# A recommendation tower: one held table fewer, row buffers per tile, and the second layer moved

### What does this kernel compute?

```python
e = jnp.stack([tbl_0[ids[:, 0]], ..., tbl_25[ids[:, 25]]], axis=1)
combined = jnp.concatenate([dense[:, None, :], e], axis=1)      # 27 vectors of 128
inter = jnp.einsum('bfd,bgd->bfg', combined, combined)
z = inter[:, iu, ju]                                            # the 351 pairs above the diagonal
h = jnp.concatenate([z, dense], axis=1)                         # 479
h = jnp.maximum(h @ W_top1 + b_top1, 0.0)                       # 512
h = jnp.maximum(h @ W_top2 + b_top2, 0.0)                       # 256
y = h @ W_top3
```

### Which lines change?

Eleven tables are held instead of twelve; the twelfth is gathered, so that a tile has 16 row slots instead of 15 (four full groups), and the held units become four pairs and three singles. Each tile has a row buffer of its own, so that a gather waits for the transposes of the same tile a turn earlier. GpSimd no longer waits for the group before to land; it waits for the second gram of the turn before ahead of tile 0's second group, as before, and now also for the first gram ahead of tile 1's last group. The second layer moves ahead of tile 1's last group of transposes.

```diff
-NUM_HOT = 12
+NUM_HOT = 11
...
-    HOT = [[f, f + 1] for f in range(0, NH - 2, 2)] + [[NH - 2], [NH - 1]]
+    HOT = [[f, f + 1] for f in range(0, 8, 2)] + [[f] for f in range(8, NH)]
...
-             + [("layer", "1b")] + TILE1[1:3] + [("dense",)] + TILE1[3:] + [("layer", "2"), ("gram", 1), ("layer", "3")])
+             + [("layer", "1b")] + TILE1[1:3] + [("dense",), ("layer", "2")] + TILE1[3:] + [("gram", 1), ("layer", "3")])
...
-        rows = sb("rows", [P, NR, D])
+        rows = sb("rows", [P, 2, NR, D])
...
         def wait_rows_free(eng, s, t, g):
-            if t == 1:
-                wait_rows(eng, s, 0, g)
-            elif s > 0:
-                wait_rows(eng, s - 1, 1, g)
+            if s > 0:
+                wait_rows(eng, s - 1, t, g)
...
                         wait_rows_free(pool, s, t, g)
-                        if s > 0:
-                            wait_landed(s, t, g)
                         if s > 0 and t == 0 and g == 1:
                             pool.wait_ge(gram_done[1], 2 * s)
+                        if s > 0 and t == 1 and g == NG - 1:
+                            pool.wait_ge(gram_done[1], 2 * s + 1)
...
-                                    out=rows[:, f, :], out_offset=None, in_=tables[f - 1],
+                                    out=rows[:, t, f, :], out_offset=None, in_=tables[f - 1],
```

More of the change, by code:

```diff
@@ L201, in load_dense @@
                 wait_rows_free(sp, s, t, 0)
-                sp.dma_start(rows[:, 0, :], dense[2 * s + t, :, :]).then_inc(dense_in[t], 16)
+                sp.dma_start(rows[:, t, 0, :], dense[2 * s + t, :, :]).then_inc(dense_in[t], 16)
             def wait_gram(s, t):
@@ L252, in _ @@
         def _(pool):
[L253 to L258, removed]
             pool.wait_ge(idx_in, 16)
@@ L492, in transposes @@
                 for m, f in enumerate(GROUPS[g]):
-                    mm = nc.tensor.transpose(psum[:, bank, m * P:(m + 1) * P], rows[:, f, :], ident_sb[:, :])
+                    mm = nc.tensor.transpose(psum[:, bank, m * P:(m + 1) * P], rows[:, t, f, :], ident_sb[:, :])
                 mm.then_inc(rows_done, 1)
```

### What did one profiled run look like?

One profiled execution on the slowest core, in us unless ns is written; L12 is line 12 of the kernel. 1 busy time (PEld: TensorE's weight loads), 2 busy tenths in 40 slices (PEclk: granted clock), 3 DMA queues, 4 the chain that ended last, 5 costly groups with the idle time before them and its releaser, 6 DMA issues.

```text
span 469.8 us, 14516 instructions
## 1 busy us (share of the span) xinstructions
PE 384.9 (82%) x6416; PEld 353.7 (75%) x6416; DVE 280.6 (60%) x190; ACT 160.0 (34%) x271; POOL 221.0 (47%) x228
## 2 busy tenths in 40 slices
PE   1876677697869899798989699798977999797837
PEld 1866576597769898698889598698867898697735
DVE  3999687545539385674795185764773456581210
ACT  2463521133404252225431252225411263134412
POOL 5878136552165525564257525564356523663000
PEclk9999889697997999799999899899997599799979
DMA  7995033210222113211321113311231103211000
GB/s 193 279 271 183 14 97 77 55 42 20 77 64 68 45 32 101 73 45 30 85 80 45 45 31 101 74 45 31 89 80 45 39 24 90 53 46 32 17 16 2
DMA packets 22607, 33.30 MB, mean 71 GB/s; under 512 B 6111, under 2 KB 14943, under 8 KB 22587
## 3 DMA queue, kind: packets, MB, share of 16 engines
q1 hardware_dynamic: 15234, 18.26, 13.9%
q0 software_dynamic: 7168, 14.69, 12.3%
q10 hardware_dynamic: 186, 0.09, 0.1%
HBM read 29.93 MB, written 0.01 MB: 64 GB/s over the span
## 4 chain that ended last, share of the span: by engine, by line
PE 69%; issue 9%; another core or an unknown queue 7%; DVE 7%; ACT 3%; SPq 2%; DMA 2%; ACTq 0%; DVEq 0%
PE psum L478 39%; PE psum L504 10%; PE psum L561 5%; PE psum L493 5%; DVE onehot L297 4%; PE psum L517 3%; PE psum L518 3%; PE psum L519 3%; SPq L183 2%; ACT feats L356 2%; DVE hot_lo L284 2%; DMA lows<-table 1%; PE psum L569 1%; DMA pairs<-gram 1%
## 5 line engine op out<-in xcount | busy, mean ns | idle before, releaser
L272 POOL DMA_INDIRECT rows<-table,idx x224 | 220.8, 986 | 207.7 <-issue 73.3
L297 DVE TENSOR_TENSOR onehot<-ids_b,psum 125x2048 fp32r<-125x2048 int16 x96 | 216.5, 2283 | 63.9 <-remote 46.3
L478 PE MATMUL psum<-onehot,hot_hi 125*128 125x256 f32 x768 | 124.8, 305 | 33.5 <-issue 12.4
L356 ACT ACTIVATE feats<-psum 128x512 f32<-128x512 f32 (+2 forms) x120 | 82.2, 708 | 203.3 <-remote 98.6
L478 PEld LDWEIGHTS psum<-onehot,hot_hi 125*128 125x128 f32 x768 | 108.3, 206 | 44.4 <-issue 35.8
L478 PE MATMUL psum<-onehot,hot_lo 125*128 125x256 f32 x768 | 121.0, 300 | 7.4 <-issue 7.3
L478 PEld LDWEIGHTS psum<-onehot,hot_lo 125*128 125x128 f32 x768 | 108.4, 206 | 11.1 <-issue 9.9
L280 DVE COPY gram<-psum 26x416 f32<-26x416 f32 x64 | 37.4, 584 | 93.7 <-PE psum L504 74.9
L504 PE MATMUL psum<-feats 128*26 128x26 f32 x4096 | 48.6, 196 | 23.0 <-issue 15.2
L504 PEld LDWEIGHTS psum<-feats 128*26 128x26 f32 x4096 | 44.0, 108 | 29.7 <-issue 25.2
L356 ACT ACTIVATE gram<-psum 26x416 f32<-26x416 f32 (+1 forms) x72 | 35.5, 493 | 40.2 <-DMA pairs<-gram 27.6
(11 more groups left out here) (24 smaller groups left out, 118.7 us busy)
## 6 DMA issues: line engine op xcount, KB each, us to landing
lows<-table SPq DMA_DIRECT2D x12, 448.0 KB
ids_b<-hot_ids SPq DMA_DIRECT2D x8, 512.0 KB
rows<-table,idx POOLq DMA_INDIRECT x224, 2.5
ids_b<-hot_ids SPq DMA_DIRECT2D x8, 256.0 KB
rows<-dense SPq DMA_DIRECT2D x16, 64.0 KB
lows<-w SPq DMA_DIRECT2D x1, 1024.0 KB
lows<-table SPq DMA_DIRECT2D x12, 52.0 KB
pairs<-gram SPq DMA_DIRECT2D x16, 39.0 KB
```

The lines of the kernel that those rows point to most:

```text
L272: pool.indirect_dma_start(out=rows[:, f, :], out_offset=None, in_=tables[f - 1], in_offset=bass.IndirectOffsetOnAxis(ap=idx[:, 2 * s + t, ...
L297: nc.vector.tensor_tensor(onehot[f % SLOTS][0:HP_ROWS, :, :], ids_b[0:HP_ROWS, f:f + 1, :].to_broadcast([HP_ROWS, HC, SB]), psum[0:HP_ROWS ...
L356: return nc.scalar.activation(o, x, ACT.Copy)
L478: mm = nc.tensor.matmul(psum[:, bank, m * SB:(m + 1) * SB], part[0:HP_ROWS, f, c, :], onehot[f % SLOTS][0:HP_ROWS, c, :], start=(part is h ...
```

### How long did it take before?

| what | value |
|---|---|
| time, median of 3 runs | 468.41 us (466.84 to 469.0) |
| profiled execution: its time, its span | 471.75 us, 469.8 us |
| TensorE busy | 384.9 us (82% of the span) |
| VectorE, ScalarE, GpSimd busy | 60%, 34%, 47% |
| 96 one-hot compares on VectorE | 216.5 us, mean 2283 ns |
| 224 gathers on GpSimd | 220.8 us, mean 986 ns; 2.5 us from issue to landing; mostly 1.25 us from one to the next |
| 44 ReLUs with bias on ScalarE | 18.4 us, mean 470 ns |
| TensorE waiting for gathered rows | 1.4 us in all, once |
| mean granted TensorE clock | 0.913 |

### What was expected?

TensorE, busy 82% of the span, was taken to bound the kernel. 468.4 - 12 - 3 (one table fewer) + 13 (second gram's wait) - 5 (shorter gram) gave about 461 us, stated as 462, range 454 to 470.

### What happened to the run time?

Change in run time: +30.1%.

The changed kernel took 610.44 us (median of 10 runs, 607.06 to 614.82) beside 469.39 us of the kernel before (10 runs): a ratio of 1.3006, with a 95% interval of 1.2955 to 1.3057. It is 30% slower; the forecast was 1.4% faster. Medians and ranges here are of all runs; a ratio and its interval leave out the few runs in a slower state and can differ a little from the quotient of the medians.

A forecast was written before the change was run, and what follows sets the result against it.

The forecast's parts named there:

- GpSimd's lost waits "gain nothing directly": GpSimd's missing waits on landed rows, like the separate buffers, gain nothing directly: TensorE waited for gathers 1.4 us in all.
- Turns of 44 us: TensorE's seven steady turns, said to follow each other every 44 us or so, with room on GpSimd, VectorE and DMA.
- One table fewer, 15 us gained: One-hot stage: 1.7 us less a turn on TensorE, about 12 us over seven turns; 3.3 us in the first.
- Second layer ahead of the last transposes, 13 us lost and 5 given back: Second gram waits 1.9 us a turn for ScalarE, 13 us in all; about 0.7 us a turn back, 5 us.
- The way to slower that I named: Tile 1's last four gathers land after the second layer; gram's wait grows to 3.5 us: 478 us; slower 0.17.

### Why was the forecast wrong?

The forecast was 462 us, 1.4% faster; the kernel takes 610 us, 30% slower. Point by point:

**GpSimd's lost waits "gain nothing directly".** This is the step that failed, and the main cause. I took GpSimd for an engine off TensorE's path, since TensorE waited for gathered rows only 1.4 us in all, and so its pace for something that could at best do no harm. How its gathers follow each other matters by itself: once they have run without a pause for 8 to 10 us (read in two turns of the changed kernel and, with runs of eleven gathers, in one of the kernel before without its landed waits), TensorE's instructions come slowly or hardly at all. In a turn of the changed kernel 23 gathers run in one stretch of 28 us, and from the ninth microsecond on TensorE issues one product per 1.4 to 2.8 us for 22 us; its idle time that waits for nothing visible grew from 39 to 160 us. With only the two old waits put back (landed rows, and tile 0's transposes ahead of tile 1's gathers) the changed kernel took 483.4 us instead of 610.4: 127 us, so that its ratio to the kernel before fell from 1.30 to 1.026. The landed waits alone brought 45 us of that. The other wait was a side effect of the single row buffer, and a useful one: when TensorE was held up, its late transposes stopped GpSimd, and TensorE caught up. Single turns fit this: pauses of 2.3 us (both waits back) and 3.3 us (the kernel before without its landed waits) ahead of tile 1's first gathers went with TensorE's return to unbroken work, while with pauses of about 1 us (the landed waits alone) it stayed held up for 25 us. The length of a pause was not varied by itself. The second buffer cut that loop. I had read the shared buffer as a limit on GpSimd only.

**The mechanism was there before the change.** With plain transfers in place of the gathers (no gathering, other rows, eleven tables) a turn took 41.3 us at the full clock; before, with twelve, it took 52 us at a granted clock of 0.93. The page of before had the signs: 19.7 us of TensorE idle ahead of one-hot products with "issue" as the reason, and in the chain 9% of issue. I read neither.

**Turns of 44 us.** The turns of the kernel before are 52 us long; 44 us was a spacing that I had laid over the trace myself, and the starts given as 133.7, 222.5 and 267 us were steps of it from 178.1 us, not rows. The sum did not use it, but read rightly a turn has 5.8 us in which TensorE is idle (busy 46.25 of 52.00 us), and those would have asked for a reason.

**One table fewer, 15 us gained.** The products saved were right (1.9 us a turn at the higher clock), and the first turn's first gram did start 3.8 us earlier (46.50 against 50.27 us), though it then stalled and ended no earlier (56.2 against 55.4 us). But with this part alone the kernel took 494.0 us, 5.1% more than before. Two gathers more (128 rows each) are issued in each turn, under the same mechanism, and TensorE's loop of instructions is now fetched again in every second turn (39 instruction packets against 13). Those turns are longer: 57.5 against 52.5 us with the waits put back, 58.2 against 41.3 us without gathers, where TensorE stands still 6.0 and 2.29 us in the first products. With eleven tables alone the two kinds of turn differ less, 57.8 against 56.3 us, and the turn that fetched nothing is itself 4 us longer than the 52 us before. So the fetches are not all of the 23 us; how these divide between gathers and fetches was not measured. The Trainium skill, in "Runtime: NRT & Kernel Launch" under "Instruction fetch mechanics", says that an engine's instructions are refilled in blocks of 16 KiB by a DMA queue of its own, and that a branch to a block no longer there stalls. The trace agrees: 39 packets are 0.64 MB, 16 KB each, and the stall stands at the start of the loop.

**Second layer ahead of the last transposes, 13 us lost and 5 given back.** The wait came (4.11 us ahead of a second gram where I had 1.9), and the second gram did not get shorter (3.20 us). Still the term was worth nothing: with the old order put back the changed kernel took 613.8 us, although the grams' waits for ScalarE fell from 25.6 to 2.6 us.

**The way to slower that I named,** last gathers later than the second layer, to 478 us, was a neighbour of the right engine by the wrong road: late rows held TensorE 1.7 us in all after the change.

**The clock** follows. It was granted 0.93 in a turn before and 0.77 after, and 0.61 in the 22.8 us in which TensorE was held up; eight products took 1.91 us at the lower level (1.2 GHz) and 1.10 us at the higher (2.4 GHz). The clock fell while TensorE stood mostly still, so it adds to the loss and doesn't start it.

**What stays open.** The runs show that gathers issued by GpSimd hold up TensorE's issue, and that as many bytes by plain loads do not. Through what the two meet was not tried. The plain loads also lay elsewhere in the turn (around the second gram and the turn's start) than the gathers; one-hot products ran beside them without a gap, at 125 GB/s, but the loads came in two bursts of some 10 us each, the gathers in one run of 28 us. The queue, the engine that issues and the rows read changed together. The Trainium skill, in "SBUF — State Buffer" under "SBUF: two separate sides", says that DMA traffic and a compute engine's accesses don't slow each other. The turn with plain loads agrees, with TensorE busy 40.07 of 41.30 us at 65 GB/s.

### What carries over to other kernels?

A wait that looks idle can be what paces an engine: before a buffer is doubled or a wait removed on an engine "off the path", ask what that engine does to the others when it runs without a pause. Idle time of the limiting engine with no visible reason is a finding to be explained first; look at what else runs in just that stretch. After any change in the length of a looped instruction stream, compare the packets of the instruction queue.

### What did the hardware show that I had not expected?

TensorE can be slowed to one instruction per 0.7 us or a multiple of it (starts 1.40, 2.10 and 2.80 us apart) by gathers that another engine issues, though they share no semaphore and no buffer with the one-hot products at hand; the gathers themselves keep their 1.25 us. And a loop whose instructions aren't all kept is fetched again in every second turn, nine packets each time, not in each: without gathers, turns of 41.3 to 42.8 and of 55.7 to 58.2 us take each other's place.
